# Four graph layers on one core: layer zero's one-hot rows in mid-step, and one gathered tile in 32 fetched row by row

**Profiler page.** The page is one execution under the profiler, slowest core; times in us unless marked ns, Lnnn a source line. Parts: engine busy times, 40 slices in busy tenths (PEclk is TensorE's granted clock), DMA queues, the critical chain, the costliest instruction groups (busy, mean ns, idle before and its releaser), DMA issues. The chain is left out here.

```text
span 12360.5 us, 142672 instructions
## 1 busy us (share of the span) xinstructions
PE 5548.9 (45%) x31869; PEld 5040.3 (41%) x31870; DVE 3697.5 (30%) x7469; ACT 1558.7 (13%) x4361; POOL 6579.7 (53%) x6906
## 2 busy tenths in 40 slices
PE   6666666666666755555555552222222322222223
PEld 5555555555555644545455541111111222222223
DVE  8444444444444532222222231111111211111111
ACT  4333333333332010000000010000000000000000
POOL 3444444444443245555555556666666466666665
PEclk5555555555555555555555565555555555555555
DMA  6111111111112521111111111111111111111111
GB/s 256 32 32 31 32 32 31 32 31 32 31 31 68 170 47 33 32 32 33 33 32 34 32 25 23 22 23 22 23 23 22 27 23 23 23 23 22 22 23 29
DMA packets 529184, 478.42 MB, mean 39 GB/s; under 512 B 366233, under 2 KB 370347, under 8 KB 526812
## 3 DMA queue, kind: packets, MB, share of 16 engines
q0 software_dynamic: 212608, 218.99, 7.8%
q1 hardware_dynamic: 314328, 254.96, 7.0%
q10 hardware_dynamic: 1925, 1.55, 0.1%
HBM read 332.66 MB, written 142.29 MB: 38 GB/s over the span
## 5 line engine op out<-in xcount | busy, mean ns | idle before, releaser
L1193 POOL DMA_INDIRECT h_rows<-h_tab,idx x3322 | 3133.9, 943 | 1869.2 <-issue 952.3
L872 POOL DMA_INDIRECT sorted_tab<-msg,row_at x1661 | 1589.8, 957 | 2202.5 <-DVE row_at L714 1733.0
L1745 PE MATMUL ps_seg<-hot,h_rows 128*64 128x80 f32 x6656 | 993.3, 343 | 3385.7 <-DVE hot L1630 2972.8
L1745 PEld LDWEIGHTS ps_seg<-hot,h_rows 128*64 128x64 f32 x6656 | 893.9, 226 | 3504.3 <-DVE hot L1630 1858.3
L1193 POOL DMA_INDIRECT a_rows<-a_tab,idx x1661 | 1566.7, 943 | 1209.8 <-DVE pre L1343 686.8
L799 PE MATMUL ps_msg<-u_win,hot_t 128*128 128x64 f32 x3328 | 1097.3, 434 | 410.3 <-DVE hot_t L731 410.3
L1674 DVE TENSOR_TENSOR acc_t<-acc_t,ps_seg 64x80 f32 x416 | 95.6, 230 | 3771.4 <-remote 3226.1
L777 PE MATMUL ps_at<-next_at,lo_t 128*128 128x98 f32 x3328 | 1185.4, 460 | 0.3
L799 PEld LDWEIGHTS ps_msg<-u_win,hot_t 128*128 128x128 f32 x3328 | 907.3, 334 | 493.0 <-DVE hot_t L731 472.2
L1398 PE MATMUL ps_pre<-ends_w,ends_of 113*128 113x64 f32 x3328 | 731.7, 412 | 456.2 <-DVE ends_of L1308 357.4
L777 PEld LDWEIGHTS ps_at<-next_at,lo_t 128*128 128x128 f32 x3328 | 894.9, 329 | 26.0
(11 more groups left out here) (224 smaller groups left out, 7348.6 us busy)
## 6 DMA issues: line engine op xcount, KB each, us to landing
sorted_tab<-acc_t SPq DMA_DIRECT2D x16, 4030.0 KB
landed_rows<-sorted_tab SPq DMA_DIRECT2D x124, 520.0 KB
lo_row<-lo_tab SPq DMA_DIRECT2D x209, 256.0 KB
h_rows<-h_tab,idx POOLq DMA_INDIRECT x3322
ends_of<-edge_t SPq DMA_DIRECT2D x208, 132.0 KB
sorted_tab<-msg,row_at POOLq DMA_INDIRECT x1661
a_rows<-a_tab,idx POOLq DMA_INDIRECT x1661
idx<-src_steps SPq DMA_DIRECT2D x624, 4.0 KB
```

The lines of the kernel that those rows point to most:

```text
L872: pool.indirect_dma_start(sorted_tab[:, :], bass.IndirectOffsetOnAxis(ap=row_at[:, r, k:k + 1], axis=0), msg[:, r, k, :], None).then_inc(s ...
L1193: pool.indirect_dma_start(dest[:, r, k, :], None, table[:, :], bass.IndirectOffsetOnAxis(ap=idx[:, r, k:k + 1], axis=0)).then_inc(landed[r ...
L1745: last = pe.matmul(ps_seg[0:F, b, 0, 0:W], rows_of[:, r, k, :], hot[:, b, k, :], start=(k == 0), stop=(k == K - 1))
```

**Starting point.**

| what | us |
|---|---|
| median of 3 runs | 12347.37 |
| the profiled execution, its time | 12362.57 |
| the profiled execution, its span in the trace | 12360.5 |
| TensorE matmul busy | 5548.9 (45%) |
| VectorE busy | 3697.5 (30%) |
| ScalarE busy | 1558.7 (13%) |
| GpSimd busy | 6579.7 (53%) |
| gathers of layers two and three (3322) busy | 3133.9 |
| GpSimd idle just before those gathers | 1869.2 |

**Reference program.**

```python
src, dst = edge_index
for layer in (L0, L1, L2, L3):
    h = maximum(layernorm(x), 0)
    x = x + layer(h)
# L0: out[src] += (h[dst] @ W) * deg_inv[src] * deg_inv[dst]     (summed by source)
# L1: m = relu(cat(h[src], h[dst], edge_attr) @ W1.T + b1) @ W2.T + b2, summed by dst, then a GRU cell
# L2: neigh = segment_sum(h[src], dst);  relu(((1 + eps) h + neigh) W1 + b1) W2 + b2
# L3: mean  = segment_sum(h[src], dst) / count;  relu(mean Wl.T + b_l + h Wr.T)
```

**Patch.** In layer zero the windows (`u_win`, `d_win`) get four buffers instead of two and are loaded a step ahead; `hot_t` of the next step is made between the two halves of a step's place look-up; TensorE spreads the next step's destinations after the fourth of eight tiles, adds the count of the next tile at the end of each tile, and closes `ps_msg` without the product with zeros. In the sums of layer zero TensorE takes the inner loop of the step before ahead of the step's own products. In layers two and three the first tile of every fourth step is no longer gathered by GpSimd: SyncE fetches 64 of its rows and ScalarE the other 64, one DMA of 256 bytes for each row, at byte offsets that VectorE works out once and that are loaded into registers eight at a time. SyncE's loads of gather indices stand between its groups of rows.

```diff
+SINGLE_R, SINGLE_K = RING - 1, 0
+SINGLE_GROUP = 8
+ROW_BYTES = 4 * F
...
+                    dve.wait_ge(singles_in, 16)
+                    dve.tensor_scalar(singles_at[:, :], singles[:, :], float(ROW_BYTES), None,
+                                      ALU.mult).then_inc(singles_placed, 1)
...
-            u_win = sb(ph, "u_win", [P, 2, F])
-            d_win = sb(ph, "d_win", [P, 2, 1])
+            u_win = sb(ph, "u_win", [P, RING, F])
+            d_win = sb(ph, "d_win", [P, RING, 1])
...
+                    def load_windows(r, s):
+
+                        base, more = window_parts_of(s, sp)
+                        hold(sp, msg_main, s - RING + 1)
+                        hold(sp, msg_past, s - RING + 1)
+                        sp.dma_start(d_win[:, r, :], dinv_of[bass.ds(base, P), :]).then_inc(win_in[r], 16)
+                        sp.dma_start(u_win[:, r, :], u_tab[bass.ds(base, P), :]).then_inc(win_in[r], 16)
...
+                    def hot_rows(i, r, s):
+
+                        need(dve, msg_main, s - 1)
+                        need(dve, msg_past, s - 1)
+                        dve.wait_ge(dst_spread, s + 1)
+                        hold(dve, win_in[r], 32 * i + 32)
+                        dve.tensor_scalar(hot_t[:, r % 2, :, :], ps_dst[:, :, :], at_row[:, 0:1], d_win[:, r, 0:1],
+                                          ALU.is_equal, ALU.mult).then_inc(hot_ready, 1)
...
-                            relate(1 - b, s + 1)
-                            codes(1 - b, s + 1, 32 * i + 16 * ((r + 1) // 2 + 1))
-                            for h in range(2):
-                                places(i, r, h)
+                            if not is_last:
+                                relate(1 - b, s + 1)
+                                codes(1 - b, s + 1, 32 * i + 16 * ((r + 1) // 2 + 1))
+                            places(i, r, 0)
+                            if not is_last:
+                                hot_rows(i + (r + 1) // RING, (r + 1) % RING, s + 1)
+                            places(i, r, 1)
...
                             for k in range(K):
-                                place(b, s, k)
+                                look_up(b, s, k)
                                 if k == 0:
                                     need(pe, msg_copied, 2 * (s - 1))
-                                    hold(pe, win_in[b], 64 * i + 32 * (r // 2 + 1))
+                                    hold(pe, win_in[r], 32 * i + 32)
                                     pe.wait_ge(hot_ready, s + 1)
-                                last = pe.matmul(ps_msg[:, b, k, :], hot_t[:, b, k, :], u_win[:, b, :], start=(k == 0),
-                                                 stop=False, skip_group_check=True)
+                                last = pe.matmul(ps_msg[:, b, k, :], hot_t[:, b, k, :], u_win[:, r, :], start=(k == 0),
+                                                 stop=(k == K - 1), skip_group_check=True)
+                                add_earlier(b, k)
+                                if k < K - 1:
+                                    count(b, s, k + 1)
+                                elif not is_last:
+                                    count(1 - b, s + 1, 0)
+                                if k == K // 2 - 1 and not is_last:
+                                    spread(1 - b, s + 1)
                             last.then_inc(msg_main, 1)
...
-                            pe.matmul(ps_msg[:, b, K - 1, :], zero_t[:, :], u_win[:, b, :], start=False, stop=True,
-                                      skip_group_check=True).then_inc(msg_done, 1)
-                            spread(1 - b, s + 1)
+                                pe.drain()
+                            pe.sem_inc(msg_past, 1)
...
+                            if not (isinstance(s, int) and s == 0):
+                                further_products((r - 1) % 2, s - 1)
                             hold(pe, acc_done, s - 1)
                             hold(pe, sums_past, s - 1)
                             hold(pe, grouped, s + 1)
                             hold(pe, hot_ready, s + 1)
                             products(r % 2).then_inc(seg_main, 1)
-                            if not (isinstance(s, int) and s == 0):
-                                further_products((r - 1) % 2, s - 1)
...
+        def single_rows(eng, kind, wanted, table, dest, turn, parts, in_place):
+
+            flat = table.bitcast(U8).rearrange("(a n) f -> a (n f)", a=1)
+            for first in range(parts.start, parts.stop, SINGLE_GROUP):
+                _, offsets = nc.values_load_multi_w_load_instructions(
+                    wanted[0:1, bass.ds(turn * P + first, SINGLE_GROUP)], engines=[kind], min_val=0,
+                    max_val=(NP - 1) * ROW_BYTES,
+                    skip_runtime_bounds_check_because="identifiers of nodes are smaller than the table")
+                for p, offset in enumerate(offsets):
+                    eng.dma_start(dest[first + p:first + p + 1, SINGLE_R, SINGLE_K, :].bitcast(U8),
+                                  flat[0:1, bass.ds(offset, ROW_BYTES)]).then_inc(in_place, 16)
...
+                        for i in first_loop_last(sp, TURNS):
+                            hold(sp, seg_done, RING * i)
+                            for r in range(RING):
+                                single_rows(sp, mybir.EngineType.SP, wanted, table, rows_of, i, sp_parts[r],
+                                            sp_rows_in[r // 2])
+                                if not (isinstance(i, int) and i == TURNS - 1):
+                                    load_index(i + 1, r)
...
+                                hold(act, seg_done, RING * i)
+                                for h in range(2):
+                                    single_rows(act, mybir.EngineType.Activation, wanted, table, rows_of, i,
+                                                act_parts[h], act_rows_in[h])
...
-                                pe.wait_ge(landed[r], LANDED * i + 16 * tiles_of(s))
+                                if r == SINGLE_R:
+                                    for h in range(2):
+                                        pe.wait_ge(sp_rows_in[h], 512 * i + 512)
+                                        pe.wait_ge(act_rows_in[h], 512 * i + 512)
+                                    pe.wait_ge(landed[r], (LANDED - 16) * i + 16 * (tiles_of(s) - 1))
+                                else:
+                                    pe.wait_ge(landed[r], LANDED * i + 16 * tiles_of(s))
```

More of the change, by code:

```diff
@@ L11 @@
 I32 = mybir.dt.int32
+U8 = mybir.dt.uint8
 P = 128
@@ L86, in tiles_of, with gnn_kernel @@
     return LAST_TILES if isinstance(s, int) and s == SUPERS - 1 else K
-def gnn_kernel(nc, x_in, src_steps, src_rows, src_cols, dst_cols, edge_t, w0bd, w1ab, w1c, w2x, wihx, whx,
+def gnn_kernel(nc, x_in, src_steps, src_singles, src_rows, src_cols, dst_cols, edge_t, w0bd, w1ab, w1c, w2x, wihx, whx,
                w21, b21, w22, b22, eps_in, wl3, wr3b, out):
@@ L123, in gnn_kernel @@
         cnt_tab = nc.dram_tensor("cnt_tab", [J, P], F32).ap()
+        single_tab = nc.dram_tensor("single_tab", [TURNS, P], I32).ap()
         def by_node(tab):
@@ L173, in gnn_kernel @@
         dinv_stored = lasting_sem("dinv_stored")
+        singles_stored = lasting_sem("singles_stored")
         (centered, squared, var_ready, rooted, normed, table_stored, ln_small) = (
@@ L275, in gnn_kernel @@
             eps_c = sb(ph, "eps_c", [P, 1])
+            singles = sb(ph, "singles", [TURNS, P], I32)
+            singles_at = sb(ph, "singles_at", [TURNS, P], I32)
             ps_deg = psum(ph, "ps_deg", [P, 512])
@@ L298, in gnn_kernel @@
             dinv_ready, dinv_turned = sem("dinv_ready"), sem("dinv_turned")
+            singles_in, singles_placed = sem("singles_in"), sem("singles_placed")
             def stretch(eng, low, high):
@@ L313, in _ @@
                     sp.dma_start(x_nm[:, :, :], by_node(x_in)).then_inc(x_loaded, 16)
+                    sp.dma_start(singles[:, :], src_singles).then_inc(singles_in, 16)
                     sp.wait_ge(zeros_ready, 1)
@@ L325, in _ @@
                         sp.dma_start(by_node(u_tab)[:, cc, :], h_nm[:, cc, :]).then_inc(table_stored, 16)
+                    sp.wait_ge(singles_placed, 1)
+                    sp.dma_start(single_tab, singles_at[:, :]).then_inc(singles_stored, 16)
                     sp.wait_ge(zeroed, 16 * FILLS)
@@ L631, in gnn_kernel @@
             ps_const = psum(ph, "ps_const", [P, 4, P])
-            win_in = [sem(f"l0_win_in{b}") for b in range(2)]
+            win_in = [sem(f"l0_win_in{r}") for r in range(RING)]
             lo_in = [sem(f"l0_lo_in{b}") for b in range(2)]
@@ L636, in gnn_kernel @@
                 sem(f"l0_{n}") for n in ("win_x", "rel_f", "rel_ready", "dst_spread", "hot_ready", "consts_set"))
-            relx_ready, dstx_spread, hotx_ready, msgx_done, msg_main, msg_done, msg_copied = (
```

(94 more changed lines are left out.)

**Forecast.** It took TensorE, waiting for VectorE, to bound layer zero and GpSimd's gathers layers two and three. About 480 us there, taken as 400, and nothing elsewhere gave 11950 us, range 11650 to 12600.

**Outcome.** The edit cost 8.5% of the run time.

The changed kernel takes 13383.85 us (median of 8 runs, 13329.91 to 13429.41) against 12346.59 us before: 1.0845 of it, 95% interval 1.0822 to 1.0868. It is some 1037 us slower.

What follows compares the result with a forecast made beforehand.

Steps and rivals of the forecast that it cites:

- the price of 0.53 us a row: Layers two and three: distance between two SyncE issues, so 64 rows take some 34 us and a turn's chain 42 to 46.
- way to the slow side: Layers two and three: rows at 0.7 us make turns some 55 us, total about 12780 us; chance of slower 0.29.
- a gather less: Layers two and three: 1.25 us in each of 104 turns if the loop follows GpSimd, at best 130 us; counted as nothing.
- Layer zero's term: Layer zero's edge loop: 2.3 us a step over 208 steps, about 480 us, taken as 400 us gained.
- the wait for the one-hot rows: Layer zero: TensorE's stand at each step's start until VectorE has the rows should go, 2.0 us a step.
- the product with zeros: Layer zero: two passes of 421 ns a step, 130.0 us in all, go, overlapped in part; counted 0.3 us a step.
- that small deduction: Layer zero: about 480 us cut to 400 because part of the gain may move into issue and ScalarE waits.
- The branches looked at first: Sums of layer zero: taking the step before's inner loop ahead of the step's own products was priced at nothing.

**Why the prediction was wrong.**

Forecast was 11950 us, 400 us less, as the sum of 400 us gained in layer zero and nothing in layers two and three. Measured were 1037 us more, outside the range.

**The main cause: issuing the rows.** In layers two and three SyncE has 64 rows to issue in each turn (four steps, 31 gathers), may begin only when the turn before has been summed, and needs 52.4 us for them in one turn of the trace, where the sums and their wait add some 5 us; over all 104 turns the issue took 53.2 us on average and the rest 4.8 us, while ScalarE was done earlier in all but two. A turn of layers two and three went from 47.3 to 58.0 us, and both layers together became 1112 us longer. With the gathers of GpSimd left out, the same 64 rows took 28.8 us and the turn 33.6 us: again the issue plus 5 us. It is SyncE itself that the gathers hold up: its register moves, which transfer nothing, took up to 1396 ns beside them and at most 38 ns without. With the index loads taken off GpSimd's path the turn stayed at 57.7 us, so the waits for indices, 504 us in layer three by the list of waits, were in the shadow of the rows.

**The step that failed** is the price of 0.53 us a row, "64 take some 34 us", to which loading the numbers, landing and the sums were to add 8 to 12 us. Measured were 53.2 us with the loads of numbers and indices, and 4.8 us for the rest. The price came from two issues of SyncE (2019.91 and 2020.44 us) that stood in a pause of GpSimd's scatters, which this row of the kernel before ends:

```profile
2021.33 0.96 POOL L872 DMA_INDIRECT sorted_tab<-msg,row_at  x1 [6.67 <-DVE row_at L714]
```

Without company a row costs even less, 28.8 / 64 = 0.45 us with the loads of its number and of the indices; beside the gathers it is 52.4 / 64 = 0.82 us. The rows in question mostly run beside gathers: 31 of them, 1.25 us apart, take some 39 of the 58 us of a turn. The prediction's way to the slow side had the right mechanism, with 0.7 us a row, 45 us for the rows, 10 us for the rest and 12780 us; it was sized too small and taken for the unlikely case.

The kernel before already showed such a delay, in layer three:

```profile
11016.50 2.39 PE L1745 MATMUL ps_seg<-hot,h_rows 128*64 128x80 f32 x16 [1.70 <-issue]
...
11027.55 0.94 POOL L1193 DMA_INDIRECT h_rows<-h_tab,idx  x1 [0.31 <-issue]
11031.74 0.23 DVE L1674 TENSOR_TENSOR acc_t<-acc_t,ps_seg 64x80 f32 x1 [15.29 <-remote]
```

TensorE's sum was over at 11018.89, but VectorE's addition of it came at 11031.74, 3.3 us after the last gather of the train had ended. In the kernel before the addition came more than 1 us after its sum in 226 of 416 steps; with gathers and scatter left out of the changed kernel, never more than 0.30 us.

The Trainium skill, "DMA: Bandwidth & Descriptors", section "Issuing engines are not separate DMA queues", says that starting DMAs on several engines saves only the time to initiate them, "which is usually small relative to the DMA itself". Here the trace does not agree: initiating 64 rows took 52.4 us, 0.82 us each, and the sums began 1.3 us after the last issue (12063.09 to 12064.37).

**What a gather less was worth** was forecast as at best 130 us. With nobody fetching the rows it was 147 us, 1.41 us a turn, so that term was right but for its size (1.25 us a turn). Measured against that, the rows cost some 1260 us: 1112 lost in layers two and three where 147 were to be had.

**Layer zero's term was right in what would go and wrong in what that is worth.** Forecast were 2.3 us a step, 2.0 for the wait for the one-hot rows and 0.3 for the product with zeros, and 400 us after 80 were taken off for other waits; with layers two and three as before the change gained 117 us, sums included. The step that failed is that small deduction: most of the gain moved. The wait for the one-hot rows went from 404.4 us to none, but TensorE's waits for the running counts that ScalarE copies (`next_at`) grew from 335 to 867 us (before 300 to 4100, after 300 to 3800 us), and ScalarE's idle time put down to "remote" from 936.1 to 1419.2 us, much of it until a train of scatters was over. The step went from 17.7 us (the prediction had 18.5) to 17.4. GpSimd's scatters were busy 1589.8 us before and 1590.3 after, and the idle time before them shrank from 2202.5 to 2127.3 us, by 75 us alone.

With the scatter left out of both kernels the step went from 12.5 to 10.3 us with the change, 2.2 us, so it is the scatter that keeps the gain away. That this is the size of the forecast is in part luck. The granted clock was 0.65 against 0.50; the 20 steps at a clock under 0.52 took 10.5 us, which leaves 2.0 us. And it is not made of the parts counted: waits of 1.6 us a step for ScalarE and VectorE stood where the 2.0 us for the one-hot rows had been, while TensorE's matmuls were busy 8.6 us a step instead of 10.5, and the product with zeros was only 0.6 us of that.

**The branches looked at first** (in the sums of layer zero, the inner loop of the step before ahead of the step's own products) were priced at nothing; the stretch of these sums became 29 us shorter. No run took this apart, so that the reordering did it is not shown.

What stays open is what holds the engines up: whether it is GpSimd's issuing of indirect DMAs or the traffic that they cause was not tried apart. Loading of the program is no likely cause: by the page after the change, the instruction queues moved 96 packets in the whole execution.

**What to carry to other kernels.**

Price an issuing engine's instructions in the company in which they will run: the same row that costs 0.45 us alone cost 0.82 us in turns filled with another engine's gathers. Work that is shared out to idle engines is worth its price only if they finish it within the turn, so multiply out count by issue time against the turn, and ask what must end before the issue may begin. And a wait that vanishes is a gain only if nothing slower closes the same loop: leave the suspected work out of both kernels and see what the change is worth then, here some 2 us a step without the scatter and 0.4 us with it.

**What the runs showed of the hardware.**

- While GpSimd's indirect DMAs are in flight, instructions of other engines are held up: register moves of SyncE took up to 1396 ns (at most 38 ns without gathers), the 64 rows of a turn 53.2 instead of 28.8 us, and in the kernel before VectorE's addition came over 1 us after the sum that it waits for in 226 of 416 steps (never over 0.30 us without gathers). Without the scatter, layer zero's step took 10.3 us instead of 17.4 with the change, and 12.5 instead of 17.7 before it.
- Eight row numbers were loaded into registers from on-chip memory in one instruction of 687 ns median (the same without gathers), 86 ns each:

```profile
L1651 SPq TENSOR_LOAD <-wanted x832: 2/687/1421, 7210.6 to 13316.8; - x167
```

The Trainium skill, "Runtime: NRT & Kernel Launch", section "Instruction fetch mechanics", gives about 200 ns a register even in bulk, for the runtime's own register loads; by that, eight would be an estimated 1.6 us. For these eight the measurement decides: 0.69 us.
